# Context and first key weights loaded ahead of the tokens, with six key units ahead of the first expert products, in a two-layer gated block

## What was changed

- The context is loaded in two halves with a semaphore each. Its first half and weight block 0 (the first keys' block) go ahead of the first tokens in the queue.
- Splitting follows: ScalarE rounds context half 0, block 0, context half 1; VectorE subtracts half 0 ahead of the first layer norm, half 1 behind it; GpSimd subtracts block 0 in four pieces ahead of the masks.
- Two new places for units: `s0` (four, ahead of the first transposes) and `s1` (two, ahead of the first expert products). The units in layer 0 after these stay 22 in number (`g1` 1 to 2, `f0` 6 to 4, `f1` 2 to 3), so 28 are done ahead of the attention loop and 36 remain in it, two in each of 18 passes.
- Key and value blocks move up in `BLOCKS`, query and output blocks down; the places where blocks are split follow.

```diff
--- before.py
+++ after.py
@@ -222,7 +222,8 @@
         ps = ctx.enter_context(nc.psum_tensor("ps", [P, 8, 512], F32))
 
 
-        ld_const, ld_had, ld_ids, ld_ctx, ld_gates = sem("ld_const"), sem("ld_had"), sem("ld_ids"), sem("ld_ctx"), sem("ld_gates")
+        ld_const, ld_had, ld_ids, ld_gates = sem("ld_const"), sem("ld_had"), sem("ld_ids"), sem("ld_gates")
+        ld_ctx = [sem(f"ld_ctx{g}") for g in range(NG)]
         ld_x = [sem(f"ld_x{g}") for g in range(NG)]
         ld_w = [sem(f"ld_w{i}") for i in range(3)]
         ld_small = sem("ld_small")
@@ -258,7 +259,7 @@
         q2T_filled, q2T_done, y1_filled, y1_taken = sem("q2T_filled"), sem("q2T_done"), sem("y1_filled"), sem("y1_taken")
 
         small_split = sem("small_split")
-        blk_hi_done, blk_done = sem("blk_hi_done"), sem("blk_done")
+        blk_hi_done, blk_done, first_keys_done = sem("blk_hi_done"), sem("blk_done"), sem("first_keys_done")
         kv_filled, kv_taken = sem("kv_filled"), sem("kv_taken")
         k_hi_done, k_done, v_hi_done, v_done = sem("k_hi_done"), sem("k_done"), sem("v_hi_done"), sem("v_done")
         q_filled, q_hi_done, q_done = sem("q_filled"), sem("q_hi_done"), sem("q_done")
@@ -292,10 +293,10 @@
                  ("B", 0), ("X", 1)] + [("U", n) for n in range(SC, NG * SC)]
 
 
-        BLOCKS = [("K", 0), ("V", 0), ("Q", 0), ("O", 0), ("K", 1), ("V", 1), ("K", 2), ("Q", 1), ("V", 2), ("O", 1), ("Q", 2),
-                  ("K", 3), ("O", 2), ("V", 3), ("Q", 3), ("V", 0), ("O", 3), ("K", 1), ("V", 1), ("K", 2), ("V", 2),
+        BLOCKS = [("K", 0), ("V", 0), ("K", 1), ("V", 1), ("K", 2), ("Q", 0), ("V", 2), ("O", 0), ("K", 3), ("Q", 1), ("V", 3),
+                  ("O", 1), ("V", 0), ("Q", 2), ("K", 1), ("O", 2), ("V", 1), ("Q", 3), ("K", 2), ("V", 2), ("O", 3),
                   ("K", 3), ("V", 3)]
-        STEP_OF_BLOCK = {0: 10, 1: 11, 2: 12, 3: 13, 4: 14, 5: 15, 6: 16, 7: 17, 9: 18, 11: 19, 13: 20, 15: 21, 17: 22}
+        STEP_OF_BLOCK = {0: 10, 1: 11, 2: 12, 3: 13, 4: 14, 5: 15, 6: 16, 7: 17, 8: 18, 10: 19, 11: 20, 12: 21, 14: 22}
 
 
         UNITS, SLOT, SLOT_ENDS = [], {}, {}
@@ -307,7 +308,8 @@
                 UNITS += [(kind, quad, n, g, j) for g in halves for n in range(4)]
                 SLOT_ENDS[j] = len(UNITS)
         NF = len(UNITS)
-        FILLS = {"a11": 1, "y2": 1, "y6": 4, "g0": 2, "g1": 1, "f0": 6, "g2": 1, "f1": 2, "d4": 0, "d5": 1, "c6": 1, "d6": 2}
+        FILLS = {"s0": 4, "s1": 2, "a11": 1, "y2": 1, "y6": 4, "g0": 2, "g1": 2, "f0": 4, "g2": 1, "f1": 3, "d4": 0, "d5": 1,
+                 "c6": 1, "d6": 2}
         FRONT_UNITS = sum(FILLS.values())
         for k in range(FRONT_UNITS, NF):
             FILLS["me"[(k - FRONT_UNITS) % 2] + str((k - FRONT_UNITS) // 2)] = 1
@@ -369,9 +371,21 @@
 
         @block.sync
         def _(sp):
+            def load_block(j):
+                kind, quad = BLOCKS[j]
+                if j >= 2:
+                    sp.wait_ge(blk_done, j - 1)
+                sp.dma_start(blk_raw[j % 2][:, :], w_blocks["KVQO".index(kind), quad]).then_inc(ld_blk[j % 2], 16)
+
+            def load_context(g):
+                s = slice(g * GT, (g + 1) * GT)
+                sp.dma_start(cT_raw[:, :, s], ctx_t[:, s].rearrange("(c p) n -> p c n", p=P)).then_inc(ld_ctx[g], 16)
+
+            load_context(0)
+            load_block(0)
             sp.dma_start(xr[:, 0:GN, :], x[0:GT, :].rearrange("(n p) d -> p n d", p=P)).then_inc(ld_x[0], 16)
+            load_context(1)
             sp.dma_start(eye[:, :], ident_in).then_inc(ld_const, 16)
-            sp.dma_start(cT_raw[:, :, :], ctx_t.rearrange("(c p) n -> p c n", p=P)).then_inc(ld_ctx, 16)
             sp.dma_start(xr[:, GN:NT, :], x[GT:T, :].rearrange("(n p) d -> p n d", p=P)).then_inc(ld_x[1], 16)
             sp.dma_start(ids_row[:, :], ids.rearrange("(a t) -> a t", a=1).broadcast_to([P, T])).then_inc(ld_ids, 16)
             sp.dma_start(ids_col[:, :], ids.rearrange("(n p) -> p n", p=P),
@@ -382,13 +396,6 @@
                 sp.dma_start(wraw[i][:, :].rearrange("p (c n) -> p c n", c=c),
                              w.rearrange("(c p) n -> p c n", p=P)).then_inc(ld_w[i], 16)
 
-            def load_block(j):
-                kind, quad = BLOCKS[j]
-                if j >= 2:
-                    sp.wait_ge(blk_done, j - 1)
-                sp.dma_start(blk_raw[j % 2][:, :], w_blocks["KVQO".index(kind), quad]).then_inc(ld_blk[j % 2], 16)
-
-            load_block(0)
             load_block(1)
             sp.dma_start(had_raw[:, :, :], had_in).then_inc(ld_had, 16)
             sp.dma_start(fc1_raw[:, :, :], fc1_t.rearrange("(c p) n -> p c n", p=P)).then_inc(ld_small, 16)
@@ -419,6 +426,8 @@
                 src = scratch[u // NH, u % NH]
                 sp.dma_start(raw[u % 2][:, :], src if what == "K" else src.rearrange("p n d -> p (n d)")).then_inc(ld[u % 2], 16)
 
+            store("s0")
+            store("s1")
             store("a11")
             load_block(2)
             store("y2")
@@ -516,11 +525,15 @@
                 nc.gpsimd.tensor_tensor(v_lo[u % 2][:, :], v_raw[u % 2][:, :], v_hi[u % 2][:, :].bitcast(F32),
                                         ALU.subtract).then_inc(v_done, 1)
 
+            pool.wait_ge(blk_hi_done, 1)
+            for n in range(4):
+                s = slice(n * D, (n + 1) * D)
+                nc.gpsimd.tensor_tensor(kv_w_lo[0][:, s], blk_raw[0][:, s], kv_w_hi[0][:, s].bitcast(F32), ALU.subtract)\
+                    .then_inc(first_keys_done if n < 3 else blk_done, 1)
             pool.wait_ge(ld_ids, 32)
             for e in range(1, NB):
                 nc.gpsimd.tensor_scalar(ge_row[:, e - 1, :], ids_row[:, :], float(e * TOK_PER_EXPERT), None, ALU.is_ge)\
                     .then_inc(masks_ready, 1)
-            block_low(0)
             for i in range(3):
                 if i == 2:
                     block_low(1)
@@ -551,9 +564,11 @@
                 d = src.rearrange("p (a two c) -> p a two c", a=2, two=2)
                 nc.gpsimd.tensor_tensor(d[:, :, 0], f[:, :, 0], f[:, :, 1], ALU.add)
                 nc.gpsimd.tensor_tensor(d[:, :, 1], f[:, :, 0], f[:, :, 1], ALU.subtract).then_inc(fly_done, 1)
-                if n < 2:
-                    block_low(4 + n)
+                if n == 1:
+                    block_low(4)
                 elif n == 3:
+                    block_low(5)
+                elif n == 4:
                     block_low(6)
                 elif n == 5:
                     key_low(0)
@@ -657,9 +672,15 @@
                         act.wait_ge(kv_stored[k % 4], 16 * (k // 4))
                     nc.scalar.activation(kv_out[k % 4][:, :], ps[:, fill_bank(k), :], ACT.Copy).then_inc(kv_taken, 1)
 
-            act.wait_ge(ld_ctx, 16)
-            nc.scalar.activation(cT_hi[:, :, :], cT_raw[:, :, :], ACT.Copy).then_inc(ctx_hi_done, 1)
+            for g in range(NG):
+                s = slice(g * GT, (g + 1) * GT)
+                act.wait_ge(ld_ctx[g], 16)
+                nc.scalar.activation(cT_hi[:, :, s], cT_raw[:, :, s], ACT.Copy).then_inc(ctx_hi_done, 1)
+                if g == 0:
+                    block_high(0)
+            take("s0")
             norm_hi(0, 0, 6)
+            take("s1")
 
             def sum_weight(i):
 
@@ -675,7 +696,6 @@
             first_expert(0)
             act.wait_ge(ld_gates, 32)
             nc.scalar.activation(tg[:, :], gl[:, :], ACT.Tanh).then_inc(tanh_done, 1)
-            block_high(0)
             norm_hi(0, 1, 6)
             sum_weight(2).then_inc(wsum_done, 1)
             act.wait_ge(ld_had, 16)
@@ -692,8 +712,8 @@
                 nc.scalar.activation(z_hi[:, g, :, :], a_sel[:, g, :, :], ACT.Copy).then_inc(z_hi_done, 1)
             take("y2")
             block_high(2)
+            take("y6")
             block_high(3)
-            take("y6")
 
 
             def tokens_back(g):
@@ -722,7 +742,7 @@
                     nc.scalar.activation(inner[:, i % 2, :], ps[:, b:b + 2, :], ACT.Silu, scale=c_gate[:, i:i + 1])\
                         .then_inc(silu_done, 1)
                     take("g" + str(i))
-                if i < 1:
+                if i == 1:
                     block_high(4)
                 if i == GN - 1:
                     tokens_back(1)
@@ -736,6 +756,7 @@
                     nc.scalar.activation(fT_hi[:, :, :], ps[:, b:b + 2, :], ACT.Copy).then_inc(fT_hi_done, 1)
                 if i == 1:
                     take("f0")
+                elif i == 3:
                     block_high(5)
                 if 0 <= i - 2 < NT:
                     act.wait_ge(s2_ready, i - 1)
@@ -744,6 +765,7 @@
                                          scale=am2[:, i % 2, 2:3], bias=ROUND).then_inc(q2_done, 1)
                 if i == 2:
                     take("f1")
+                elif i == 4:
                     block_high(6)
                 elif i == 5:
                     key_high(0)
@@ -894,10 +916,15 @@
                 s = slice(g * GT, (g + 1) * GT)
```

(22 more changed lines are left out.)

## The program it belongs to

```python
# layer 0: the context serves as the weights of four experts, chosen by token id
x = x + tanh(g_xattn[0]) * experts(layernorm(x), ids, ctx, ctx, ctx)
#   experts: g = silu(h @ Wg[e].T); u = h @ Wu[e].T; y = (g * u) @ Wd[e].T; take y where the token's expert is e
x = x + tanh(g_ffn[0]) * ternary_ffn(layernorm(x))      # quantised weights and tokens, Walsh-Hadamard before the last product
# layer 1: attention of 16 heads of 128 over the context
q = layernorm(x) @ Wq / sqrt(128); k = ctx @ Wk; v = ctx @ Wv
x = x + tanh(g_xattn[1]) * (softmax(q k^T) v) @ Wo
x = x + tanh(g_ffn[1]) * (shared(layernorm(x)) + routed(layernorm(x)))   # 32 experts, 8 chosen per token
```

## Where the time went without the edit

| | |
|---|---|
| median of 3 runs | 615.82 us (610.44 to 616.7) |
| the profiled execution, its own time | 612.76 us |
| its span in the trace | 611.0 us |
| TensorE (PE) busy | 548.5 us, 90% |
| VectorE (DVE) busy | 398.0 us, 65% |
| ScalarE (ACT) busy | 362.3 us, 59% |
| GpSimd (POOL) busy | 338.3 us, 55% |
| TensorE's share of the chain that ended last | 74% |

### One profiled run, no edit

One profiled execution on the slowest core, in us unless ns is written; L12 is line 12 of the kernel. 1 busy time (PEld: TensorE's weight loads), 2 busy tenths in 40 slices (PEclk: granted clock), 3 DMA queues, 4 the chain that ended last, 5 costly groups with the idle time before them and its releaser, 6 DMA issues.

```text
span 611.0 us, 9318 instructions
## 1 busy us (share of the span) xinstructions
PE 548.5 (90%) x3210; PEld 467.5 (77%) x3210; DVE 398.0 (65%) x786; ACT 362.3 (59%) x689; POOL 338.3 (55%) x285
## 2 busy tenths in 40 slices
PE   1999878998988999999999899999957948999995
PEld 1778656777777999999999899999945747777773
DVE  5868868689775444444454645666677576888884
ACT  2642233656567777677676666877722904767672
POOL 1687346598164776766556645677525621554440
PEclk9999989999988999999999999999996969999999
DMA  7611227100343556544444333323030007776732
GB/s 258 231 53 51 104 86 234 61 35 18 95 148 119 162 169 179 148 156 134 126 156 139 109 98 105 87 70 87 18 104 1 2 6 275 235 237 230 243 125 70
DMA packets 55070, 75.84 MB, mean 124 GB/s; under 512 B 5488, under 2 KB 34416, under 8 KB 55024
## 3 DMA queue, kind: packets, MB, share of 16 engines
q1 hardware_dynamic: 55024, 75.24, 38.6%
HBM read 57.27 MB, written 17.96 MB: 123 GB/s over the span
## 4 chain that ended last, share of the span: by engine, by line
PE 74%; DVE 16%; ACT 5%; issue 2%; DMA 1%; POOL 1%; SPq 0%; DVEq 0%; ACTq 0%
PE ps L1221 21%; PE ps L1223 20%; PE ps L1222 20%; PE ps L1312 4%; PE ps L1414 2%; PE ps L1398 2%; DVE ln_y L871 1%; DVE h L881 1%; DMA cT_raw<-in_ctx_t 1%; PE ps L1421 1%; DVE ln_t L869 1%; ACT q2T L732 1%; PE ps L1427 1%; PE ps L1235 1%; DVE st L851 1%
## 5 line engine op out<-in xcount | busy, mean ns | idle before, releaser
L572 POOL TENSOR_TENSOR probs<-probs,rsum 128x512 f32<-128x512 f32 x64 | 66.8, 1043 | 81.6 <-DVE rsum L1008 81.6
L1003 DVE TENSOR_REDUCE nmax<-ps 128x2 f32<-128x512 f32 x64 | 44.1, 689 | 42.0 <-PE ps L1223 40.8
L658 ACT ACTIVATE kv_out<-ps 128x512 f32<-128x512 f32 x64 | 38.5, 601 | 45.8 <-PE ps L1223 45.7
L769 ACT ACTIVATE probs<-ps,nmax 128x256 f32<-128x256 f32 x128 | 59.5, 474 | 4.9 <-DVE nmax L1003 4.9
L994 DVE TENSOR_TENSOR pT_lo<-ps,pT_hi 128x512 fp32r<-128x512 f32 x64 | 44.3, 691 | 25.4 <-ACT pT_hi L775 24.2
L833 ACT ACTIVATE e_hi<-e_r 128x1024 fp32r<-128x1024 f32 x32 | 34.0, 1062 | 34.6 <-PE ps L1223 24.6
L501 POOL TENSOR_TENSOR w_hi<-w_raw,zeros 128x256 fp32r<-128x256 f32 x32 | 20.1, 628 | 59.6 <-PE ps L1223 38.4
L507 POOL TENSOR_TENSOR kv_w_lo<-blk_raw,kv_w_hi 128x1024 fp32r<-128x1024 f32 x15 | 37.4, 2494 | 24.6 <-ACT kv_w_hi L650 24.6
L775 ACT ACTIVATE pT_hi<-ps 128x512 fp32r<-128x512 f32 x64 | 38.4, 600 | 21.2 <-PE ps L1312 21.2
L999 DVE TENSOR_TENSOR oT_lo<-ps,oT_hi 128x512 fp32r<-128x512 f32 x32 | 22.1, 692 | 40.7 <-ACT oT_hi L779 40.7
L1188 DVE SCALAR_TENSOR_TENSOR e_r<-ps,cw_row 128x1024 f32<-128x1024 f32 x32 | 39.2, 1224 | 14.0 <-PE ps L1223 14.0
(11 more groups left out here) (245 smaller groups left out, 1892.8 us busy)
## 6 DMA issues: line engine op xcount, KB each, us to landing
cw_row<-cw_scratch SPq DMA_DIRECT2D x32, 512.0 KB, 4.9
blk_raw<-in_w_blocks SPq DMA_DIRECT2D x23, 512.0 KB, 3.7
k_scratch<-kv_out SPq DMA_DIRECT2D x32, 256.0 KB, 2.2
v_scratch<-kv_out SPq DMA_DIRECT2D x32, 256.0 KB, 2.4
k_raw<-k_scratch SPq DMA_DIRECT2D x32, 256.0 KB, 2.8
v_raw<-v_scratch SPq DMA_DIRECT2D x32, 256.0 KB, 2.6
w_raw<-in_w_t SPq DMA_DIRECT2D x32, 128.0 KB, 4.7
xr<-in_x SPq DMA_DIRECT2D x2, 512.0 KB, 6.3
```

The source lines that it names most:

```text
L572: nc.gpsimd.tensor_tensor(probs[:, b, :, :], probs[:, b, :, :], rsum[:, b, :].unsqueeze(2).to_broadcast([P, 2, S]), ALU.mult).then_inc(pro ...
L769: last = nc.scalar.activation(probs[:, b, t, :], ps[:, S_BANK[b], t * S:(t + 1) * S], ACT.Exp, bias=nmax[:, b, t:t + 1], accum_out=esum[:, ...
L1003: V.tensor_reduce(nmax[:, b, :], ps[:, S_BANK[b], :].rearrange("p (t k) -> p t k", t=2), AX.X, ALU.max, negate=True).then_inc(max_done, 1)
```

## Measured

Slower: a run takes 0.89% more time than it did.

The changed kernel took 620.03 us (median of 10 runs, 617.66 to 622.51), the kernel before beside it 614.29 us (median of 10). The ratio over all these runs is 1.0089, 95% interval 1.0054 to 1.0124: slower by 0.9%, where 610 us were forecast. The span of the profiled execution grew from 611.0 to 616.3 us.

The account below looks back on a forecast made before the run. TensorE was taken to set the pace in the attention loop. Savings of 8.4 us there and 1 us in the feed-forward part, less 3.5 us at the start, made about 6 us: 615.8 becomes 610 us, range 603.5 to 615.5.

Parts of the forecast that it names:

- The start 3.5 us later: Start of the kernel: later tokens, slow first matmuls and a later second layer norm put the start 3.5 us later.
- The re-ordered blocks are split in time: Weight blocks in their new order: each is split before it is needed, so no time was charged for it.
- Six units fewer give 8.4 us: Attention loop: TensorE sets the pace and a unit costs 1.4 us, so six fewer take away about 8.4 us.
- 1 us in the feed-forward part: Feed-forward part: the second unit at g1 fills part of TensorE's 3.5 us wait for GpSimd, gaining 1 us.
- The other side: Start and feed-forward part: later tokens push expert products back 10 us or more, f0 loses cover; ending near 619 us.

## Looking back

### Why the prediction was wrong

The forecast was 610 us, from 8.4 us saved by six units fewer in the attention loop, 1 us saved in the feed-forward part and 3.5 us lost at the start. Measured: 620.03 us against 614.29, a ratio of 1.0089.

**The main cause: the six early units ran out of output tiles.** Units are copied out into four tiles in turn, and the fifth unit must wait until the first has been stored. The stores stand in the same queue as the loads of the start: the first unit was copied out at 12.17 us, its store was issued at 18.52 behind the loads, and it landed 6.7 us later, where the median store to the same place took 2.2 us. ScalarE stood 6.16 us for it, and its weight sums and the first expert's copy came late. TensorE waited 4.05 us for that copy and did its next matmuls 0.43 us apart instead of 0.23 for some 3.4 us, at a granted clock of 0.54. With two more output tiles alone the start was 1.8 us later than in the kernel before instead of 8.4, and the kernel took 613.37 us beside 614.32 (ratio over the runs 0.9998, 95% interval 0.9972 to 1.0025). The stores landed as late there, 6.6 us after their issue; what was gone was the wait for them. The Trainium skill's page "DMA: Bandwidth & Descriptors" says under "Queues, rings and completion order" that each DMA engine takes the descriptors of a ring in order; the slow landing behind 3 MB of weights agrees with that, though no run here sent the store another way.

**"The start 3.5 us later": the step that failed.** The prediction summed late tokens, slow first matmuls and a late layer norm, and had no term for the copies out; the start came 8.4 us later. The parts that it did name were near: tokens at 8.16 us (forecast 9.7), first unit at 8.61 (9), first expert product at 20.60 (19.5). What was missed is the reuse of the output tiles. Without that wait the forecast of 3.5 us would have been too high (1.8 and 2.5 us in the two runs with six output tiles). The 1 to 2 us that TensorE was to wait for the second group's layer norm did not come: in the changed kernel it ran straight from the products into the transposes at 26.09 us.

**"The re-ordered blocks are split in time": wrong too, in two places that cost time.** The split of one block was moved to the fifth tile of the feed-forward part. There it held ScalarE for 1.06 us, and GpSimd's half of it (127.84 us, 2.38 us long) began just ahead of VectorE's clipping, which then took 2.92 us where it had taken 1.01; the tile came 2.3 us later. With the two splits back at earlier tiles the clipping took 1.00 us and the 2.3 us were gone in the trace. And the attention loop's first unit needed a key block that was split only behind the two queries and behind an output block: TensorE waited 2.46 us and the first pass lost 3.5 us. With the key block exchanged with the output block alone, that wait and that loss were gone. About 1.5 of the 3.5 us go with the lower clock behind the wait (0.56 granted): with the splits of the feed-forward part moved back alone, TensorE waited 2.45 us at the same place, its clock stayed at 1.00, and the pass lost 1.9 us.

**"Six units fewer give 8.4 us": right in its mechanism.** Passes with two units took 9.37 us and passes without 6.58, so a unit cost 1.4 us, and TensorE was the limit with units and without, as read. From the second head's output to the last one's the changed kernel won 6.6 us on the kernel before, and the four runs that took away one or more of the other losses 8.1 each. The missing 1.5 us are a pass in which the changed kernel's TensorE ran at a granted clock of 0.51, behind a wait of 1.82 us; with the key block moved it ran that pass at 1.00 behind 1.83 us.

**"1 us in the feed-forward part": 2.0 us, but not by the step that was named.** A second unit was to fill part of TensorE's 3.5 us wait for GpSimd in front of the feed-forward part's first transposes. It did, and the wait fell to 2.1 us, but the transposes came no earlier by it: 6.53 us after VectorE's first product in the kernel before, 6.56 in the changed one. VectorE set the pace there, without idle time, and the 2.0 us are those of one small step of a layer norm, which took 2.29 us while GpSimd split a block and 0.16 us once that split stood a tile later. This is read from the two traces; no run moved that split alone. The later split may have had a price, which no run shows alone: TensorE waited for the block that was split there, the third key block, 2.5 us in the changed kernel and 4.0 with all three repairs, and with those the stretch from the second to the fourth tile lost 2.1 us, the whole gain.

**The other side.** The way to a slower time that was named (619 us: tokens so late that the expert products come back 10 us later) gave nearly the right time by luck: the tokens were early enough, and the expert products came late for another reason.

With all three repairs the kernel took 607.87 us beside 614.32 (ratio over the runs 0.9883, 95% interval 0.9845 to 0.9922): the change was worth about the 6 us that the sum said, and three losses, the first of them the largest, took more than that away. The sum's terms met that total in part by luck: against the kernel before, the repaired one lost 2.5 us at the start (3.5 in the forecast), gained nothing in the feed-forward part (1) and 8.9 in the loop (8.4). Against the changed kernel, by the traces, the start gave back 5.9 us, the fifth tile 2.3, the loop's first pass 3.5 and the rest of the loop 2.1, most of it the pass at the lower clock; between the second and the fourth tile, where the wait for the third key block grew, 2.0 were lost.

### What to carry to other kernels

When work is moved to where an engine is idle, follow its results out as well as its operands in: count the output buffers against the units moved, and look at when the first buffer's store can leave a queue that is full of loads. An engine held by such a wait is charged with all that stands behind it in its program; here ScalarE's copy of a unit nobody was waiting for held up the weight sums and the first expert. Work moved into a wait brings what waits behind it no nearer, as long as what ends the wait comes no earlier: look at what the engine waits for. When a list of blocks is re-ordered, write down for each block who needs it first and what else runs on the splitting engines at that moment.

### What the runs showed of the hardware

- A VectorE operation on SBUF that meets a GpSimd subtraction can last until that one is over: the clipping took 2.92 us when GpSimd's 2.38 us operation had begun 0.01 us ahead of it, and 1.00 to 1.01 us otherwise in the rows above. The Trainium skill's page "SBUF — State Buffer" says under "Who interferes with whom" that the two engines share a pair of ports, and that while VectorE is in a mode that uses both, the later one blocks fully; the trace agrees, as the clipping ended 0.55 us behind GpSimd's operation. In the kernel before, a step on 128x4 elements took 2.29 us instead of 0.16 and ended 0.02 us behind a GpSimd subtraction of 2.36 us.
- After a wait of 4.05 us TensorE's matmuls of 512 columns came 0.43 us apart at a granted clock of 0.54 (the level of 1.2 GHz), and 0.23 us apart at 1.00 (2.4 GHz) from 34.9 us on. So the wait cost more than its own length, 1.6 us more (eight matmuls at 0.2 us).
- The same wait need not cost the same in two profiles: behind 2.46 us at the loop's start the granted clock was 0.56, behind 2.45 us at the same place, with two splits moved back, 1.00.
